# Linear attention and a Mamba layer on eight cores: state sums by accumulating transposes, and decay and input of the scan in exchanged memories

## The chip, the cores and the metric

The kernel runs on the 8 cores of one Trainium2 chip, one batch element per core; the cores share nothing but the chip's memory. Times are device microseconds of the slowest core. The engines of a core are named TensorE (PE in the rows, its weight loads PEld), VectorE (DVE), ScalarE (ACT), GpSimd (POOL) and SyncE (SP), which here only issues DMAs.

## The reference

Two layers on x of 512 tokens x 512 features per batch element. The first is linear attention with a conditioned output:

```
xn = ln(x); q = softmax(xn@Wq + bq, features of a head); k = softmax(xn@Wk + bk + mask, tokens)
v = (xn@Wv + bv) * mask; y = q @ (k^T v);  x1 = x + silu(ln(y)*(1+scale) + shift) @ W_out + b_out
```

The second is a Mamba layer on x1 with 1024 channels and 16 states:

```
xz = modulated_ln(x1) @ in_proj.T;  x_in, z = split(xz)
u  = silu(causal_conv4(x_in))
dt_r, B, C = split(u @ x_proj.T);   dt = softplus(dt_r @ dt_proj.T + bias);   A = -exp(A_log)
for each token t:
    h[d,n] = h[d,n] * exp(dt[t,d]*A[d,n]) + dt[t,d]*u[t,d]*B[t,n]
    y[t,d] = sum_n h[d,n]*C[t,n]
out = x1 + gate * (((y + u*D) * silu(z)) @ out_proj.T)
```

All in fp32.

## The kernel before

The change lies in the recurrence, which takes the time from about 135 us to the end. Channels lie on partitions, tokens along the free axis. The 1024 channels are 8 channel tiles c of 128 (CT); the 16 states of a tile are 8 units k of two states each (UN, NU = 2), so a unit is a block of 128 x 2 x 512 and there are 64 units u = 8c + k. Each unit runs through four engines, in programs written out by hand with semaphores as the only order between them:

- ScalarE (L625): two exponentials exp(dt * A) of 128 x 511 into the decay, a ring of two in PSUM (`dA`, banks of `bankA`). The first token's decay is zeroed once, so that one scan runs over both states. Exponentials of u wait for scan u-2.
- VectorE (L820, `times_b`): dtu * B into `work[u % 8]` in SBUF, one 128 x 1024 product. `dtu` = dt * u of the tile (L807, `make_dtu`) lies in PSUM, B (`b_bc`) in SBUF, each of its rows spread over all partitions by DMA.
- VectorE (L871): the scan h = h * decay + input, in place in `work`. From u = 5 (`SCAN_FIRST`) on, the product of u+1 is issued ahead of the scan of u; before that, behind it.
- GpSimd (L964): `work` times C, in place.
- TensorE (L486): the sum over states, as products with the identity, two of 128 x 512 per unit, accumulated in one PSUM bank (`ybank`) over a channel tile. A product in fp32 is two passes in the trace.

A product waits for the sum of u-8 (ring of eight). Once in a tile VectorE takes the sum out of the bank and adds u*D (L825, `finish_y`, at k = 3 of the next tile), and the next tile's first sum waits for that. GpSimd then multiplies by silu(z) (L955, `gate`), folds the gate into a row block of the output weights (L966) and adds the two halves of softplus (L949, `add_dt`).

Between the units the engines have further work. TensorE has jobs that use two PSUM banks in turn (`jobbank`): D, dt of a tile; Z, a tile of z; A and M, products of finished channel tiles with the output weights (four and two tiles deep), which VectorE adds to x (L831, `add_o`). All jobs of a list `BEHIND[c]` run behind tile c's last sum, D at k = 4. The last products (B0, B1 and `late_o`, L469) fill o banks near the end; the very last unit isn't summed by TensorE but by VectorE in two halves (L881 to L890). L893 adds the result to x.

B and C are written to a scratch tensor (`bc_d`) and come back as 14 DMAs of 512 KB (L260), in the order C0, B2, C1, B3, ... C5, B7, C6, C7. B of the first two units does not come by DMA: TensorE spreads their four rows into `bankA` (L461, `first_b`), and VectorE (L838) and ScalarE (L612, L629) copy them into `b_bc`.

Of the kernel before, what the change touches and what calls it, by code (L numbers as in the profile page):

```python
# [9 lines left out]
ALU = mybir.AluOpType  # L10
# [11 lines left out]
def build(nc, d):  # L22
# [13 lines left out]
    WR = 8  # L36
    DTS = 3
    assert (TT, DT, CT, XP) == (4, 4, 8, 96)
# [11 lines left out]
    with ctx:  # L50
# [22 lines left out]
        soft = sb("soft", 128)  # L73
        nkmax, ksum, rksum = soft[:, 0:4], soft[:, 4:8], soft[:, 8:12]
# [18 lines left out]
        def place(name, n, skip=0):  # L93
# [18 lines left out]
        w_xp = tiled(place("w_emb", CT * XP, CT * D), CT)  # L112
        w_dt = place("w_emb", DI, CT * (D + XP))[0:R]
        W2 = CT * (D + XP) + DI
        assert W2 + 2 * NU * T <= 2 * DT * C

# [10 lines left out]
        work = [tiled(a, NU) for a in [place("w_gate", NU * T, w * NU * T) for w in range(5)]  # L127
                + [place("bq", NU * T), place("w_emb", NU * T, W2), place("w_emb", NU * T, W2 + NU * T)]]
        assert len(work) == WR
# [7 lines left out]
        dA = [bankA[:, 0:NU, :], bankA[:, NU:2 * NU, :]]  # L137

        first_b = [bankA[:, n, :] for n in range(2 * NU)]
# [8 lines left out]
        def in_half(bank, half, m):  # L148
# [11 lines left out]
            "sz_done", "filled0", "filled1", "evacuated0", "evacuated1", "bcd_stored", "b_mm", "first_b_low", "first_b_mid", "first_b_high", "o_mm", "o_done", "out_stored")}  # L160
# [10 lines left out]
        BEHIND = [["Z2"], ["Z3"], ["Z4", "Z5"], ["Z6", "Z7"], ["A0", "A1"], ["A2", "A3"], ["M2", "M3"], []]  # L171
        D_AT, LAST_O = 4, ["B0", "B1"]
        number = {n: k for k, n in enumerate(FIRST + [n for c in range(CT) for n in ([f"D{c + 2}"] if c + 2 < CT else []) + BEHIND[c]] + LAST_O)}
# [4 lines left out]
        def products(name):  # L178
            return {"P": CT, "Z": DT, "D": 1, "A": HALF, "M": MIDDLE - HALF}[name[0]]
# [25 lines left out]
        LATE_O_AT = (4, 5)  # L205
        SCAN_FIRST = 5
# [11 lines left out]
        def _(sp_):  # L218
# [39 lines left out]
            for part, g in [pg for g in range(2, NG) for pg in (("C", g - 2), ("B", g))] + [("C", NG - 2), ("C", NG - 1)]:  # L258
                bc, first, s = (b_bc, 0, b_in) if part == "B" else (c_bc, N, c_in)
                sp_.dma_start(bc[:, g * GN:(g + 1) * GN, :],  # L260
                              bc_rows[:, (first + g * GN) * T:(first + (g + 1) * GN) * T].to_broadcast([P, GN * T])).then_inc(s[g], 16)
# [8 lines left out]
        def _(pe):  # L270
# [115 lines left out]
            def run(name, ks):  # L386
# [8 lines left out]
                for k in ks:  # L395
# [3 lines left out]
                    elif name[0] == "D":  # L399
                        c = int(name[1])  # L400
                        mm = pe.matmul(out, w_dt[:, c * P:(c + 1) * P], xd[0:R, :], **ends)
                    elif name[0] in "AM":
# [56 lines left out]
            for n in range(2 * NU):  # L459
                row = ident[0:XP, R + n:R + n + 1].to_broadcast([XP, P])  # L460
                pe.matmul(first_b[n], row, xd[0:XP, :], start=True, stop=True).then_inc(S["b_mm"], 1)  # L461
            run("D1", [0])
# [7 lines left out]

            for c in range(CT):
                for k in range(UN):
                    u = c * UN + k
                    if k == 0 and c:
                        pe.wait_ge(S["y_raw"], c)
                    elif k == 0:
                        pe.wait_ge(*is_evacuated("D0"))
                    if u == LAST - 1:
                        for t in (0, 1):
                            late_o(t, MIDDLE)  # L480
                        pe.wait_ge(S["bx_done"], LAST + 1)
                        late_o(2, MIDDLE)
                    if u < LAST:
                        pe.wait_ge(S["hc_done"], u + 1)
                        for n in range(NU):
                            mm = pe.matmul(ybank, ident[:, :], work[u % WR][:, n, :],  # L486
                                           start=(k == 0 and n == 0), stop=(u in (LAST - 1, c * UN + UN - 1) and n == NU - 1))
                        mm.then_inc(S["reduced"], 1)
# [7 lines left out]
                for name in BEHIND[c]:  # L496
                    run(name, range(products(name)))

            pe.wait_ge(S["scanned"], LAST)
# [5 lines left out]
        def _(act):  # L505
# [104 lines left out]
            act.wait_ge(S["b_mm"], 2)  # L610
            act.wait_ge(S["ada_done"], 2 * DT)
            act.activation(b_bc[:, 1, :], bankA[:, 1, :], ACT.Identity).then_inc(S["first_b_mid"], 1)  # L612

            for c in range(CT):
                for k in range(UN):
# [3 lines left out]
                    if u < len(dA):  # L619
                        act.wait_ge(S["dA_zeroed"], u + 1)  # L620
                    else:
                        act.wait_ge(S["scanned"], u - len(dA) + 1)
# [4 lines left out]
                    if u == 0:  # L627
                        act.wait_ge(S["b_mm"], 2 * NU)
# [4 lines left out]
                    if c == 0 and 1 <= k < 5:  # L633
                        softplus(1, k - 1)
# [385 lines left out]
```

## Time and profile before

| | |
|---|---|
| median of 3 runs | 396.19 us (396.15 to 396.4) |
| profiled execution, span of the slowest core (core 2) | 384.9 us; no time of its own is given beside it |
| spans of the 8 cores | 378.7 to 384.9 us |
| TensorE busy | 306.0 us, 79% |
| VectorE busy | 332.8 us, 86% |
| ScalarE busy | 181.2 us, 47% |
| GpSimd busy | 229.4 us, 60% |

A span runs from the first to the last instruction of a core. Busy shares are means over stages with different limits; what bounds a stage is read from that stage. In the rows below, L12 is a line of the kernel before, `[1.26 <-X]` the idle time of an engine ahead of an instruction and what ended it, and PEclk the granted TensorE clock as a share of full speed (1.00 is 2.4 GHz, 0.50 is 1.2 GHz).

### The profile page before, as it was taken

The numbers are of one execution on the slowest core, as the hardware profiler recorded it, in microseconds if no ns is written. First come the engines' busy times: TensorE is split into PE (matmuls) and PEld (weight loads), VectorE is DVE, ScalarE is ACT, GpSimd is POOL, SyncE is SP. The second block draws the span as 40 slices with busy tenths as digits, with TensorE's granted clock in tenths as the row PEclk, the third lists the DMA queues.
The fourth block names the chain that finished last, engine by engine and source line by source line (L and its number), as shares of the span: only waits on it lengthen the run. The fifth ranks groups of instructions, "written<-read, shape, count | busy, mean of one in ns | idle before, by whom it ended". The sixth has DMA issues, their size and how long they took to land.

```text
span 384.9 us, 2928 instructions; the slowest of 8 cores (378.7 to 384.9 us)
## 1 busy us (share of the span) xinstructions
PE 306.0 (79%) x914; PEld 157.9 (41%) x914; DVE 332.8 (86%) x340; ACT 181.2 (47%) x324; POOL 229.4 (60%) x129
## 2 busy tenths in 40 slices
PE   6999797699499985485866869869869759666995
PEld 2788686357477421122322324324224224222341
DVE  4799962867796587799999999999999999998976
ACT  3635837521256575136566436575665345332210
POOL 2397339215500026568879878877977967966640
PEclk9999899899699999889999999999999999978899
DMA  7999999300000767910000000000000000000002
GB/s 193 328 332 297 306 314 354 114 0 2 0 3 0 224 106 255 337 67 0 2 0 0 0 0 1 0 2 0 0 1 0 0 0 2 0 0 0 1 0 109
DMA packets 6337, 32.23 MB, mean 84 GB/s; under 512 B 721, under 2 KB 849, under 8 KB 4274
## 3 DMA queue, kind: packets, MB, share of 16 engines
q1 hardware_dynamic: 6176, 31.92, 26.2%
q10 hardware_dynamic: 146, 0.13, 0.2%
q8 instruction: 7, 0.11, 0.1%
q14 instruction: 8, 0.07, 0.1%
HBM read 30.93 MB, written 1.11 MB: 83 GB/s over the span
## 4 chain that ended last, share of the span: by engine, by line
DVE 35%; PE 24%; issue 17%; DMA 12%; ACT 4%; POOL 4%; SPq 2%; DVEq 0%; ACTq 0%; POOLq 0%
DVE arena L871 15%; DVE arena L820 12%; DMA w_inx<-in_w_inx 5%; DMA arena<-bc_d 5%; PE bankA L374 4%; PE bankA L289 4%; PE bankB L330 4%; PE bankB L486 2%; POOL winx_lo L931 2%; ACT bankA L625 2%; PE bankA L283 2%; PE bankB L469 2%; POOL arena L964 2%; SPq L260 2%; PE bankB L398 2%
## 5 line engine op out<-in xcount | busy, mean ns | idle before, releaser
L964 POOL TENSOR_TENSOR arena<-arena 128x1024 f32<-128x1024 f32 x63 | 150.9, 2395 | 69.4 <-DVE arena L871 44.0
L486 PE MATMUL bankB<-arena,ident 128*128 128x512 f32 x252 | 127.1, 640 | 56.8 <-POOL arena L964 48.3
L871 DVE TENSOR_TENSOR_SCAN arena<-bankA,arena 128x1024 f32<-128x1024 f32 x64 | 146.0, 2282 | 0.1
L625 ACT ACTIVATE bankA<-arena,neg_a 128x511 f32<-128x511 f32 x128 | 83.1, 682 | 114.4 <-DVE arena L871 113.9
L486 PEld LDWEIGHTS bankB<-arena,ident 128*128 128x128 f32 x252 | 46.4, 198 | 135.7 <-POOL arena L964 81.4
L820 DVE TENSOR_TENSOR arena<-bankB,arena 128x1024 f32<-128x1024 f32 x64 | 77.4, 1209 | 6.1 <-DMA arena<-bc_d 5.8
L409 PE MATMUL bankB<-arena,w_inz 128*128 128x512 f32 x64 | 29.0, 596 | 0.7 <-ACT arena L582 0.7
L672 DVE SCALAR_TENSOR_TENSOR arena<-arena 128x1024 f32<-128x1024 f32 x16 | 24.4, 1554 | 0.6 <-DVE arena L703 0.6
L791 DVE SCALAR_TENSOR_TENSOR arena<-bankA,cols,arena 128x511 f32<-128x511 f32 (+2 forms) x24 | 18.0, 748 | 7.2 <-ACT arena L569 6.5
L906 POOL TENSOR_TENSOR rstd<-mv,minus_half 128x1 f32<-128x1 f32 x12 | 7.7, 646 | 26.9 <-DVE mv L661 26.9
L409 PEld LDWEIGHTS bankB<-arena,w_inz 128*128 128x128 f32 x64 | 12.0, 190 | 16.7 <-issue 15.1
L406 PE MATMUL bankB<-arena 128*128 128x512 f32 x40 | 18.0, 602 | 0.0
L374 PE MATMUL bankA<-arena 128*128 128x512 f32 x32 | 16.0, 652 | 0.8 <-ACT arena L554 0.8
L330 PE MATMUL bankB<-arena 128*128 128x256 f32 x64 | 14.5, 389 | 0.0
L941 POOL TENSOR_TENSOR gatev<-gatev,cols 128x4 f32<-128x4 f32 x1 | 0.2, 202 | 22.5 <-ACT arena L576 22.5
L330 PEld LDWEIGHTS bankB<-arena 128*128 128x128 f32 x64 | 12.6, 199 | 1.7
L406 PEld LDWEIGHTS bankB<-arena 128*128 128x128 f32 x40 | 7.9, 198 | 10.3 <-issue 10.3
L569 ACT ACTIVATE arena<-bankA,cols 128x512 f32<-128x512 f32 x8 | 6.2, 774 | 12.4 <-PE bankA L429 8.0
L532 ACT ACTIVATE arena<-arena,soft 128x64 f32<-128x64 f32 x32 | 10.7, 336 | 1.7 <-DVE soft L722 1.7
L424 PE MATMUL bankA<-xmT_hi,winx_hi 128*128 128x256 f32 x32 | 7.0, 337 | 5.1 <-DVE xmT_hi L676 5.1
L931 POOL TENSOR_TENSOR winx_lo<-w_inx,winx_hi 128x1024 fp32r<-128x1024 f32 x4 | 9.3, 2350 | 2.9 <-ACT winx_hi L541 2.9
L928 POOL TENSOR_TENSOR arena<-arena,soft 128x512 f32<-128x512 f32 x4 | 4.1, 1044 | 10.9 <-DVE soft L731 10.9
(145 smaller groups left out, 428.5 us busy)
## 6 DMA issues: line engine op xcount, KB each, us to landing
arena<-bc_d SPq DMA_DIRECT2D x14, 512.0 KB, 15.1
arena<-in_w_emb SPq DMA_DIRECT2D x4, 1024.0 KB, 20.8
arena<-in_w_ada SPq DMA_DIRECT2D x4, 1024.0 KB, 30.2
w_inx<-in_w_inx SPq DMA_DIRECT2D x1, 2048.0 KB, 18.9
arena<-in_w_gate SPq DMA_DIRECT2D x1, 2048.0 KB, 7.6
w_inz<-in_w_inz SPq DMA_DIRECT2D x1, 2048.0 KB, 14.8
arena<-in_w_out SPq DMA_DIRECT2D x1, 2048.0 KB, 9.5
arena<-in_x SPq DMA_DIRECT2D x4, 256.0 KB, 5.8
```

What stands on the lines that cost most here:

```text
L330: mm = pe.matmul(bankB[:, m, half_of(half)], wk[:, k, m * P:(m + 1) * P], xnT[:, k, half_of(half)], start=(k == 0), stop=(k == DT - 1))
L374: mm = pe.matmul(bankA[:, t, :], sT[:, k, t * P:(t + 1) * P], wo[:, k, :], start=(k == 0), stop=(k == DT - 1))
L406: mm = pe.matmul(out, uy[:, c, t * P:(t + 1) * P], w_out[:, c, :], **ends)
L409: mm = pe.matmul(out, w_inz[:, k, c * P:(c + 1) * P], xmT[:, k, :], **ends)
L486: mm = pe.matmul(ybank, ident[:, :], work[u % WR][:, n, :], start=(k == 0 and n == 0), stop=(u in (LAST - 1, c * UN + UN - 1) and n == NU ...
L625: e = act.activation(dA[u % len(dA)][:, n, 1:T], dt[:, c % DTS, 1:T], ACT.Exp, scale=neg_a[:, s:s + 1])
L672: dve.scalar_tensor_tensor(w[:, m, :], w[:, m, :], 1.0, cond_bc, ALU.mult, ALU.mult, accum_out=out[:, m:m + 1]).then_inc(done, 1)
L791: dve.scalar_tensor_tensor(u[:, s:T], bankA[:, j % 4, 0:T - s], column("conv_w", 4 * j + 3 - s), u[:, s:T], ALU.mult, ALU.add).then_inc(S[ ...
L820: dve.tensor_tensor(work[u % WR], two, b_bc[:, NU * k:NU * (k + 1), :], ALU.mult).then_inc(S["bx_done"], 1)
L871: dve.tensor_tensor_scan(w, dA[u % len(dA)].rearrange("p n t -> p (n t)"), w, 0.0, ALU.mult, ALU.add).then_inc(S["scanned"], 1)
L931: pool.tensor_tensor(winx_lo[:, k, :], w_inx[:, k, :], winx_hi[:, k, :], ALU.subtract).then_inc(S["winx_lo"], 1)
L964: pool.tensor_tensor(work[u % WR], work[u % WR], c_bc[:, NU * k:NU * (k + 1), :], ALU.mult).then_inc(S["hc_done"], 1)
```

## The change

- The decay of a unit goes to SBUF, a ring of three (`RING_A`); its exponentials wait for scan u-3.
- The products dtu * B go to PSUM, a ring of two (`inputs`, the banks where the decay was). The product of u+1 waits for scan u-1. The scan reads SBUF (decay) and PSUM (input) and writes `work` in SBUF, now a ring of five; it waits for the sum of u-5. The product of u+1 is ahead of the scan of u from the first unit on.
- The first two units' B rows stay where TensorE spread them, and the products overwrite them in place, with a copy of dtu in SBUF. As `b_bc` lacks them then, two DMAs (B0, B1) follow at the end of the 14.
- In tiles 0 to 6 the state sum is made by transposes that accumulate: eight of 128 x 128 per unit, four token blocks of two states, all into `ybank`. ScalarE copies the transposed sum to SBUF (`yT_sb`, at k = 4 of the next tile), TensorE turns it back in four transposes (job Y, k = 4), and `finish_y` reads it from the job bank at k = 6 (k = 5 in the last tile). The last tile keeps the products with the identity.
- TensorE issues the sum of unit u-3 (`LAG`) at step u. The long jobs Z, A and M of a tile no longer stand behind the tile before it but are split into halves over k = 0 to 3 of the tile; D moves from k = 4 to 7, B0 and B1 from 4, 5 to 6, 7. The additions move to k = 3 and 5, gate(c) to k = 7 (5 in the last tile). In the tail the sums of the last two summed units come behind three late products.

```diff
-    WR = 8
+    WR = 5
+    RING_A, RING_B = 3, 2
+    LAG = 3
...
-        dA = [bankA[:, 0:NU, :], bankA[:, NU:2 * NU, :]]
+        inputs = [bankA[:, 0:NU, :], bankA[:, NU:2 * NU, :]]
...
-        BEHIND = [["Z2"], ["Z3"], ["Z4", "Z5"], ["Z6", "Z7"], ["A0", "A1"], ["A2", "A3"], ["M2", "M3"], []]
+        LONG = [[], ["Z2"], ["Z3"], ["Z4", "Z5"], ["Z6", "Z7"], ["A0", "A1"], ["A2", "A3"], ["M2", "M3"]]
+        Y_AT, D_AT, LAST_O = 4, 7, ["B0", "B1"]
...
-        EVACUATE_Z_AT, ADD_O_AT, ADD_MIDDLE_AT = (5, 6), (5, 6), (2, 3)
-        FINISH_AT, GATE_Y_AT = 3, [7] + [4] * (CT - 1)
+        EVACUATE_Z_AT, ADD_O_AT = (4, 6), (3, 5)
+        EVACUATE_Y_AT = 4
+        FINISH_AT, GATE_Y_AT = [6] * (CT - 2) + [5], [7] * (CT - 2) + [5]
...
+            def reduce(u):
+
+                c, k = u // UN, u % UN
+                if k == 0 and c:
+                    pe.wait_ge(S["yT_sb"], c)
+                elif k == 0:
+                    pe.wait_ge(*is_evacuated("D0"))
+                pe.wait_ge(S["hc_done"], u + 1)
+                for n in range(NU):
+                    if c < CT - 1:
+                        for t in range(TT):
+                            mm = pe.matmul(ybank[:, t * P:(t + 1) * P], work[u % WR][:, n, t * P:(t + 1) * P], ident[:, :], is_transpose=True,
+                                           start=(k == 0 and n == 0 and t == 0), stop=(k == UN - 1 and n == NU - 1 and t == TT - 1))
+                    else:
+                        mm = pe.matmul(ybank, ident[:, :], work[u % WR][:, n, :], start=(k == 0 and n == 0), stop=(u == LAST - 1 and n == NU - 1))
+                mm.then_inc(S["reduced"], 1)
...
+            for t in (0, 1):
+                late_o(t, MIDDLE)
+            pe.wait_ge(S["bx_done"], LAST + 1)
+            late_o(2, MIDDLE)
+            for u in range(LAST - LAG + 1, LAST):
+                reduce(u)
...
+                    if u >= RING_A:
+                        act.wait_ge(S["scanned"], u - RING_A + 1)
                     for n in range(NU):
                         s = c * N + NU * k + n
-                        e = act.activation(dA[u % len(dA)][:, n, 1:T], dt[:, c % DTS, 1:T], ACT.Exp, scale=neg_a[:, s:s + 1])
+                        e = act.activation(dA[u % RING_A][:, n, 1:T], dt[:, c % DTS, 1:T], ACT.Exp, scale=neg_a[:, s:s + 1])
...
+            def times_b(u):
+
+                c, k = u // UN, u % UN
+                out = inputs[u % RING_B]
+                if u < FIRST_B:
+                    dve.wait_ge(S["b_mm"], NU * (u + 1))
+                    two = dtu_sb.rearrange("p (a t) -> p a t", a=1).to_broadcast([P, NU, T])
+                    dve.tensor_tensor(out, out, two, ALU.mult).then_inc(S["bx_done"], 1)
+                    return
                 dve.wait_ge(S["dtu_done"], c + 1)
...
+                dve.wait_ge(S["scanned"], u - RING_B + 1)
                 two = dtu.rearrange("p (a t) -> p a t", a=1).to_broadcast([P, NU, T])
-                dve.tensor_tensor(work[u % WR], two, b_bc[:, NU * k:NU * (k + 1), :], ALU.mult).then_inc(S["bx_done"], 1)
+                to = NU * k
+                dve.tensor_tensor(out, two, b_bc[:, to:to + NU, :], ALU.mult).then_inc(S["bx_done"], 1)
...
+                    if u < LAST:
+                        times_b(u + 1)
                     dve.wait_ge(S["bx_done"], u + 1)
                     dve.wait_ge(S["a_ready"], u + 1)
-                    dve.tensor_tensor_scan(w, dA[u % len(dA)].rearrange("p n t -> p (n t)"), w, 0.0, ALU.mult, ALU.add).then_inc(S["scanned"], 1)
-                    if u < SCAN_FIRST:
-                        times_b(0, k + 1)
+                    if u >= WR:
+                        dve.wait_ge(S["reduced"], u - WR + 1)
+                    flat = lambda a: a.rearrange("p n t -> p (n t)")
+                    dve.tensor_tensor_scan(flat(work[u % WR]), flat(dA[u % RING_A]), flat(inputs[u % RING_B]), 0.0, ALU.mult, ALU.add).then_inc(S["scanned"], 1)
```

## Rows read from the trace of the kernel before

**Rows 1.** Cores: span, mean granted clock.
```profile
core 2: 384.9 us, clock 0.960
...
core 7: 383.0 us, clock 0.951
```

**Rows 2.** Busy time by engine in the recurrence (stretch, length, busy, clock, DMA share, GB/s).
```profile
210.00:372.00 162.00, 129.40 (x273) 50.81 (x274) 160.02 (x108) 76.88 (x115) 127.11 (x62) 0.97 0.00 0
```

**Rows 3.** Waits of VectorE from 110 us on: total us, times, longest.
```profile
DVE arena L820 <- DMA arena<-bc_d: 5.8, 3, 2.5
...
DVE arena L888 <- PE bankB L486: 3.5, 1, 3.5
...
DVE arena L831 <- PE bankB L406: 1.7, 1, 1.7
```

**Rows 4.** Timeline of VectorE, 110 to 176 us: start, us, instruction.
```profile
134.85 0.69 DVE L841 TENSOR_TENSOR arena<-arena 128x512 f32<-128x512 f32 x1
...
140.26 1.20 DVE L820 TENSOR_TENSOR arena<-bankB,arena 128x1024 f32<-128x1024 f32 x1
141.50 2.29 DVE L871 TENSOR_TENSOR_SCAN arena<-bankA,arena 128x1024 f32<-128x1024 f32 x1
...
154.16 1.23 DVE L820 TENSOR_TENSOR arena<-bankB,arena 128x1024 f32<-128x1024 f32 x1 [1.99 <-DMA arena<-bc_d]
...
161.35 1.22 DVE L820 TENSOR_TENSOR arena<-bankB,arena 128x1024 f32<-128x1024 f32 x1 [2.52 <-DMA arena<-bc_d]
...
168.00 0.68 DVE L807 TENSOR_TENSOR bankB<-arena 128x512 f32<-128x512 f32 x1
168.71 1.23 DVE L820 TENSOR_TENSOR arena<-bankB,arena 128x1024 f32<-128x1024 f32 x1
169.85 2.28 DVE L871 TENSOR_TENSOR_SCAN arena<-bankA,arena 128x1024 f32<-128x1024 f32 x1
172.05 1.20 DVE L820 TENSOR_TENSOR arena<-bankB,arena 128x1024 f32<-128x1024 f32 x1
173.16 2.28 DVE L871 TENSOR_TENSOR_SCAN arena<-bankA,arena 128x1024 f32<-128x1024 f32 x1
175.36 1.20 DVE L820 TENSOR_TENSOR arena<-bankB,arena 128x1024 f32<-128x1024 f32 x1
```

**Rows 5.** The scratch tensor's DMAs: issue duration min/median/max, first and last start; landing.
```profile
L260 SPq DMA_DIRECT2D arena<-bc_d x14: 339/622/1769, 135.4 to 145.2; - x14
...
DMA to landing us min/median/max: 3.9/14.9/21.3
```

**Rows 6.** Timeline of TensorE, transposes near 55 us and near the start.
```profile
55.20 1.91 PE L305 MATMUL bankA<-ident,arena 128*128 128x128 f32 x16
...
11.23 2.10 PE L297 MATMUL bankA<-ident,arena 128*128 128x128 f32 x8 [0.35 <-DVE arena L666]
```

**Rows 7.** Timeline of VectorE in the last tile and the tail.
```profile
354.17 0.72 DVE L825 SCALAR_TENSOR_TENSOR arena<-arena,cols,bankB 128x512 f32<-128x512 f32 x1
354.81 0.69 DVE L831 TENSOR_TENSOR arena<-bankB,arena 128x512 f32<-128x512 f32 x1
355.41 1.22 DVE L820 TENSOR_TENSOR arena<-bankB,arena 128x1024 f32<-128x1024 f32 x1
...
366.47 4.47 DVE L871 TENSOR_TENSOR_SCAN arena<-bankA,arena 128x1024 f32<-128x1024 f32 x2
...
376.25 0.42 DVE L888 TENSOR_TENSOR arena<-arena,bankB 128x256 f32<-128x256 f32 x1 [3.54 <-PE bankB L486]
```

**Rows 8.** Timeline of TensorE in the tail: late products.
```profile
369.97 4.46 PE L469 MATMUL bankB<-arena 128*128 128x512 f32 x10
```

**Rows 9.** Timeline of GpSimd in the tail: a gate and a multiplication by C.
```profile
364.52 1.27 POOL L955 TENSOR_TENSOR arena<-arena 128x512 f32<-128x512 f32 x1
...
368.84 2.35 POOL L964 TENSOR_TENSOR arena<-arena 128x1024 f32<-128x1024 f32 x1 [0.74 <-DVE arena L871]
```

**Rows 10.** Busy time by engine, columns as in rows 2, in the stretch at half clock.
```profile
341.90:348.70 6.80, 5.75 (x7) 1.85 (x6) 6.60 (x4) 2.77 (x5) 4.83 (x3) 0.50 0.00 0
```

More of the change, by code:

```diff
@@ L111, in build @@
         w_out = tiled(place("w_emb", CT * D), CT)
[L112 to L115, printed above, removed]
+        w_dt = place("w_emb", DI, CT * D)[0:R]
+        W2 = CT * D + DI
+        w_xp = tiled(place("w_emb", CT * XP, W2), CT)
+        assert W2 + 2 * T + 2 * NU * T <= 2 * DT * C
+        dA = [tiled(a, NU) for a in (place("w_emb", NU * T, W2 + 2 * T), decay_1[:, :], place("w_emb", NU * T, W2 + 2 * T + NU * T))]
         wq_hi = tiled(part("wq_hi", WD, "w_inx"), DT)
@@ L126, in build @@
         uy = tiled(place("xn", CT * T), CT)
-        work = [tiled(a, NU) for a in [place("w_gate", NU * T, w * NU * T) for w in range(5)]
-                + [place("bq", NU * T), place("w_emb", NU * T, W2), place("w_emb", NU * T, W2 + NU * T)]]
-        assert len(work) == WR
+        work = [tiled(place("w_gate", NU * T, w * NU * T), NU) for w in range(WR)]
+        yT_sb, dtu_sb = place("bq", T), place("bv", T)
         dt, xd = tiled(place("ekT", DTS * T), DTS), place("att", T)
@@ L257, in _ @@
             bc_rows = d["bc_d"].rearrange("n t -> (n t)").rearrange("(a m) -> a m", a=1)
-            for part, g in [pg for g in range(2, NG) for pg in (("C", g - 2), ("B", g))] + [("C", NG - 2), ("C", NG - 1)]:
-                bc, first, s = (b_bc, 0, b_in) if part == "B" else (c_bc, N, c_in)
-                sp_.dma_start(bc[:, g * GN:(g + 1) * GN, :],
+            later = range(FIRST_B, UN)
+            for part, g in ([pg for i, k in enumerate(later) for pg in (("C", i), ("B", k))] + [("C", g) for g in range(len(later), NG)]
+                            + [("B", k) for k in range(FIRST_B)]):
+                bc, to, first, s = (b_bc, g, 0, b_in) if part == "B" else (c_bc, g, N, c_in)
+                sp_.dma_start(bc[:, to * GN:(to + 1) * GN, :],
                               bc_rows[:, (first + g * GN) * T:(first + (g + 1) * GN) * T].to_broadcast([P, GN * T])).then_inc(s[g], 16)
@@ L401, in run @@
                         mm = pe.matmul(out, w_dt[:, c * P:(c + 1) * P], xd[0:R, :], **ends)
+                    elif name[0] == "Y":
+                        pe.wait_ge(S["yT_sb"], int(name[1]) + 1)
+                        mm = transposes(out, [yT_sb[:, t * P:(t + 1) * P] for t in range(TT)])
                     elif name[0] in "AM":
@@ L473, in _ @@
                     u = c * UN + k
[L474 to L488, printed above, removed]
+                    if u >= LAG:
+                        reduce(u - LAG)
+                    if k // 2 < len(LONG[c]):
+                        name = LONG[c][k // 2]
+                        half = products(name) // 2
+                        run(name, range(half * (k % 2), half * (k % 2 + 1)))
+                    if k == Y_AT and c:
+                        run(f"Y{c - 1}", [0])
                     if k == D_AT and c + 2 < CT:
```

88 lines of the change are left out of this document (35 added, 53 removed).

## The prediction

> **What bounds the kernel now.** First the spans of the cores: core 2 is the slowest with 384.9 us, core 7 follows with 383.0 [rows 1]. The median of the timed runs is 396.19 us, 11.3 above the span of the profiled execution; no time of its own is shown for that execution, so I take 11.3 us as what lies around its span and carry it over unchanged. Next the busy time by stretch: from 210 to 372 us VectorE is busy 160.02 of 162.00 us, GpSimd 127, TensorE 129, ScalarE 77 [rows 2]. So in the recurrence VectorE is the bound, and mostly through one instruction, the scan of L871, 64 of them at 2.28 us [rows 4]. What VectorE still waits for from 110 us on [rows 3]: three waits for the rows of B in the first channel tile (5.8 us), one wait of 1.7 for TensorE's product M3 (L406, added at L831), and one of 3.5 at the tail, for the state sum in PSUM. ScalarE does not stand among them: the ring of two for the decay costs VectorE nothing today, so a ring of three has nothing to give back there. Only the order on VectorE, the opening and the tail can move the time.
>
> **Steady state: the new wait.** Per unit VectorE now does the dtu-B product (L820) and the scan: 3.31 us from product to product (172.05 to 175.36), 1.11 from product to scan and 2.20 from scan to product [rows 4]. The scan lasts 2.28, so the product starts 0.08 us before the scan is over: nothing in it waits on that scan, since it writes another of eight buffers. After the change the product of unit u+1 writes one of only two PSUM inputs, which scan u-1 has just read, and waits for `scanned` of exactly the instruction ahead of it on its own engine. What such a wait costs the trace shows three times. The product at 168.71 waits for dtu, which ends at 168.68: a gap of +0.03 in place of -0.08, so 0.11. The scan at 141.50 waits for its product of 140.26: 1.24 instead of 1.11, so 0.13. And after a product that waited, the scan comes after 1.14 (168.71 to 169.85) instead of 1.11, so 0.03 more [rows 4]. I take 0.12 + 0.03 = 0.15 us per product that directly follows its scan. Behind the waiting product stand on VectorE the next scan, and behind that GpSimd's multiplication by C and TensorE's sum: nothing covers it.
>
> The skill speaks against this: "VectorE: DVE Perf Modes", section "The DRAIN you can't avoid", has chained VectorE instructions cost the same with a semaphore after each as with one at the end, so that sems need not be counted. By it this term is zero. The rows do not agree (0.03 behind a wait, -0.08 without); I keep the rows, and the Trainium skill's rule gets its own rival below.
>
> How many: products are issued in steps u = 8 to 62, 55 of them, in channel tiles 1 to 7. The wait is covered where another VectorE instruction lies between scan and product: dtu for the next tile (6 steps), finish_y (7), the additions of A0 to A3 and M2 (5; M3's shares its step with finish_y). 55 - 18 = 37, and one more in tile 0 behind its last DMA wait: 38 x 0.15 = 5.7 us. Ends: 38 x 0.11 = 4.2; above, 38 x 0.18 = 6.8 if the landing in PSUM adds what separates the longest and the shortest row; below, zero.
>
> **Where operands lie.** The scan reads decay from SBUF and input from PSUM instead of the reverse, the product writes PSUM instead of SBUF. No row has the first. Near rows of 512 elements: into PSUM 0.68 (L807), SBUF to SBUF 0.69 (L841) [rows 4], PSUM and SBUF into SBUF 0.72 and 0.69 (L825, L831) [rows 7]. I take zero; +-0.02 on 64 scans gives +-1.3 us for the range. ScalarE's exponentials into SBUF and its seven new copies of the state sum hide behind its idle half [rows 2].
>
> **Opening.** The copies of the first B rows to SBUF go; a second dtu in SBUF and in-place products come. From the sum at 134.85 (0.69): dtu in SBUF to 136.2, product 0 to 137.4, dtu in PSUM to 138.1, product 1, scan 0 from about 139.2, where it now starts at 138.1. With the products always ahead of the scans, product 4 still waits for its DMA until 154.16, a wait of 1.99 now. From there scan 3, product 5 and scan 4 take 1.14 + 2.31 + 1.14 + 2.28 = 6.9 and end at 161.0, just short of 161.35, where product 6 has its rows [rows 4]. So the 1.1 us lost at the start are hidden by the B transfers; uncovered they would cost 1.1 plus 0.15 for each of four products. Two transfers are new, B0 and B1 for tile 1. SP issued the 14 by 145.2 at a median of 0.62 us each, and the slowest took 21.3 from issue to landing [rows 5], so the last lies in SBUF by 166.5. The two new ones queue behind; four transfers of the same size fall between the arrival at 161.35 and that end, 1.3 us each. B0 by 167.8, B1 by 169.1; needed at 168.8 and 172.3. Zero; at the mean spacing of all 14 (31 us, 2.2 each) it would be 168.7 and 170.9, still zero. Upper end 1 us.
>
> **TensorE in tiles 0 to 6.** A unit's sum was four passes (two products of 128x512, 0.43 each). Now it is eight transposes: 16 took 1.91 us, 0.12 each; the slow ones near the start 2.10 for 8, 0.26 [rows 6]. So 0.95 us, at worst 2.1, both under VectorE's 3.4. Accumulating transposes have no row; these two are my bounds and 0.95 my value. A ring of five lets scan u wait for sum u-5, made four units earlier. The bank is now emptied by ScalarE at k=4 (waits for scan 8c+1, then 1.3 of exponentials and 0.6): sum 8c starts some 2.8 us late, against a slack of about 10. The product jobs wait for gates too: the second half of M2 for GpSimd's gate(5), 3.7 us behind scan 55; its addition comes behind scan 58, 10.3 later. M3 likewise, now at k=5 instead of k=3. So the 1.7 us wait for M3 goes, even at the half clock that caused it (0.50 granted from 341.9 to 348.7) [rows 10]. -1.7 on core 2, whose row it is; core 7 is not known to have it from any row, so I leave its 383.0 as it is.
>
> **Tail.** Call E the end of scan 61. By the durations of [rows 7] (finish 0.64, addition 0.60, product to scan 1.13) the last scan ends at E+5.65, and VectorE needs the sum 1.75 later, as now (372.7, where its wait begins, against 370.94), at E+7.4. GpSimd: multiplication 61 to E+2.4, gate(6) 1.27 to E+3.65, multiplication 62 to E+6.0 [rows 9]. TensorE waits for gate(6) from E+1.8, then does three late products (6 passes, 2.6: ten took 4.46 [rows 8]), sums 61 and 62 (8 passes, 3.4) and ends at E+9.75 with its pipeline. VectorE idles 2.35 in place of 3.54 [rows 7]: -1.2. The moved late products (k=6, 7 instead of 4, 5) end at E+1.8, before that gate. Ends: 0 and -2.
>
> **Sum.** Core 2: 384.9 + 5.7 - 1.7 - 1.2 = 387.7. Core 7: 383.0 + 5.7 - 1.2 = 387.5. Slowest 387.7, plus 11.3: 399.0 us, +0.7%. Its own range is 397.2 to 401.0.
>
> **Rivals.**
> 1. *The wait is free* (0.17). For it: the rule above, and that a product with its wait long satisfied costs nothing. Against it: three intervals in [rows 4]. Then core 2 has 382.0 and core 7 381.8: 393.3 us, faster.
> 2. *The wait costs about half* (0.10), 0.07 each, because only the -0.08 overlap is lost: 2.7 instead of 5.7, 396.0 us: no change.
> 3. *TensorE at half clock in the tail* (0.11). With transposes TensorE's busy time in the stretch of [rows 2] falls by some 0.8 us for each of about 45 units, from 129 to about 93 of 162 us, and half clock is granted in this kernel at times even now [rows 10]. From gate(6) on there are 14 passes, 0.43 each; all at half clock add 6.0 us, 405 us; one stretch of 3.4 us (half of that in [rows 10]) adds 1.7, 400.7. It decides once TensorE enters the late products slow. Against it: direct sums, no transposes, in the last tile. In tiles 1 to 6 the half clock costs nothing, by the slacks above. "TensorE: Matmul & The Clock Gate", part on PE-mode transpose, in the Trainium skill, says that transposes do not engage the full clock as matmuls do; it would make this rival likelier, though no row of accumulating transposes exists here.
>
> **How the numbers follow.** Forecast 0.62, rivals 0.17, 0.10, 0.11. A change of less than 0.2% (0.8 us) cannot be told from none. Faster: rival 1 and a tail of rival 2, 0.20. Same: most of rival 2, 0.09. Slower: the rest, 0.71. The range goes to rival 2 below and the first step of rival 3 above: 395.5 to 402.0; rival 1 stays out.
>
> **What would show it.** VectorE from product to product 3.46 us where nothing lies between, scan to product 2.31 instead of 2.20; a tile of 28.5 to 28.8 instead of 27.9. No wait at L831's successor; the tail wait near 2.4. The waits on B in tile 0 still there, and product 6 at the same time. Wrong is the forecast if the period stays 3.31, if B0 makes product 8 wait, or if the granted clock falls behind 365 us.

## The result, and the profile after

The changed kernel takes 401.42 us (median of 4 runs, 400.43 to 401.94) against 396.29 for the kernel before in the same session (4 runs, 396.15 to 396.43). The medians differ by 5.1 us (a ratio of 1.013); the ratio on record is 1.0158, 95% interval 1.0116 to 1.0201, which is 4.6 to 8.0 us. Ratios with an interval are formed of the fast runs alone (in some runs a part of the cores shows a lower clock and the time is longer), medians of all runs, so the two need not match. The forecast was slower by 2.8 us, at 399.0. The direction holds, the size does not; that 401.42 still lies inside the stated range of 395.5 to 402.0 is luck, as that upper end came from a half clock in the tail that did not occur.

In TensorE's clock the two profiled executions are not alike, and this has to be known before spans are compared: ahead of the recurrence the changed kernel ran it at 0.81 on every core, the kernel before at 0.96 on core 2. So I compare parts of the span. First the cores of the changed kernel (span, mean granted clock):

```profile
core 1: 399.7 us, clock 0.794
...
core 4: 392.6 us, clock 0.784
...
core 6: 399.7 us, clock 0.781
```

The two windows below are those of core 6, ahead of the recurrence and inside it: stretch, length, busy time and count of PE, PEld, DVE, ACT and POOL, clock, DMA share, GB/s.

```profile
20.00:60.00 40.00, 40.00 (x174) 34.19 (x173) 32.60 (x47) 22.08 (x83) 24.87 (x17) 0.81 0.88 299
185.00:365.00 180.00, 123.38 (x496) 79.97 (x495) 176.35 (x115) 95.49 (x141) 139.04 (x67) 0.75 0.00 1
```

VectorE is still the bound: 176.35 of 180 us busy. Its timeline in tile 2 on the same core (start, duration, instruction, idle time before it) shows the new rhythm:

```profile
211.16 1.23 DVE L850 TENSOR_TENSOR bankA<-bankB,arena 128x1024 f32<-128x1024 f32 x1
212.30 2.28 DVE L897 TENSOR_TENSOR_SCAN arena<-decay,bankA 128x1024 f32<-128x1024 f32 x1
214.69 1.23 DVE L850 TENSOR_TENSOR bankA<-bankB,arena 128x1024 f32<-128x1024 f32 x1
215.82 2.28 DVE L897 TENSOR_TENSOR_SCAN arena<-arena,bankA 128x1024 f32<-128x1024 f32 x1
...
232.11 0.72 DVE L856 SCALAR_TENSOR_TENSOR arena<-arena,cols,bankB 128x512 f32<-128x512 f32 x1
232.75 1.23 DVE L850 TENSOR_TENSOR bankA<-bankB,arena 128x1024 f32<-128x1024 f32 x1
...
236.08 0.67 DVE L833 TENSOR_TENSOR bankB<-arena 128x512 f32<-128x512 f32 x1
236.79 1.23 DVE L850 TENSOR_TENSOR bankA<-bankB,arena 128x1024 f32<-128x1024 f32 x1
...
391.04 0.42 DVE L912 TENSOR_TENSOR arena<-arena,bankB 128x256 f32<-128x256 f32 x1 [2.67 <-PE bankB L504]
```

From product to product it is now 3.53 us (211.16 to 214.69) where [rows 4] have 3.31 (172.05 to 175.36). The scan, now with its decay in SBUF (`decay` and `arena` in the rows) and its input in PSUM, still lasts 2.28. What has grown is the step from scan to product: 2.39 (212.30 to 214.69; the mean is 2.38) instead of 2.20. The product used to start 0.08 us before the scan's end and now starts 0.11 after it. Where another instruction lies between, as finish_y at 232.11, nothing is added: the product comes 0.08 before its end as ever.

The trace also shows what stands in the gap. A wait on a semaphore can be a record of its own, named EVENT_SEMAPHORE, on VectorE's instruction queue (DVEq). L847 is the wait on `scanned`; in the window from 214 to 215 us of the same core (count, duration in ns, first and last start):

```profile
L847 DVEq EVENT_SEMAPHORE  x1: 21/21/21, 214.6 to 214.6; - x1
```

The scan ends at 214.58, this wait starts at 214.6 (0.04 later in the trace) and takes 0.02, and the product starts at 214.69. The product's wait on `dtu_done`, written ahead of it in the source, has no record of its own: the product's record carries it. Note that the idle time ahead of the product carries no bracket, so it stands in no table of waits. It is seen only by subtracting starts. The tail's wait is 2.67 against 3.54 in [rows 7].

Splitting the span on every core at the starts of scan 8 and scan 63 gives the sizes:

| kernel | scan 8 to scan 63 | scan 63 to the end | cores |
|---|---|---|---|
| before | 193.7 us | 16.3 us | all but 2 and 3, which have the wait for M3 and 195.5 and 195.4 |
| changed | 201.2 us | 15.4 us | all |

So the touched part is 7.5 us longer in the recurrence and 0.9 shorter behind it: +6.6 us, inside the interval of the measured ratio.

### The profile page after: what moved, and what is told of

The parts are those of the page before. It is cut to its first block, busy times and chain, and to the rows that moved or that the text cites. A ratio compares the mean times of both kernels' runs of the same rounds, so it can differ in the third digit from the quotient of the medians.

```text
span 399.7 us, 3500 instructions; the slowest of 8 cores (392.6 to 399.7 us)
## 1 busy us (share of the span) xinstructions
PE 309.1 (77%) x1166; PEld 203.9 (51%) x1166; DVE 341.8 (86%) x341; ACT 184.5 (46%) x329; POOL 230.3 (58%) x129
## 3 DMA queue, kind: packets, MB, share of 16 engines
HBM read 31.98 MB, written 1.11 MB: 83 GB/s over the span
## 4 chain that ended last, share of the span: by engine, by line
DVE 34%; PE 34%; issue 18%; DMA 6%; POOL 4%; SPq 2%; ACT 1%; DVEq 0%; POOLq 0%; ACTq 0%
DVE arena L897 25%; DMA arena<-bc_d 5%; PE bankA L384 4%; PE bankA L299 4%; PE bankB L340 4%; DVE bankA L850 4%; POOL arena L988 4%; PE bankB L504 2%; PE bankB L408 2%; PE bankB L299 2%; PE bankA L293 2%; SPq L270 2%; PE bankB L329 1%; PE bankA L378 1%; PE bankA L437 1%
## 5 line engine op out<-in xcount | busy, mean ns | idle before, releaser
L501 PE MATMUL bankB<-ident,arena 128*128 128x128 f32 x448 | 81.8, 344 | 61.4 <-POOL arena L988 38.2
L501 PEld LDWEIGHTS bankB<-ident,arena 128*128 128x128 f32 x448 | 68.4, 180 | 95.6 <-POOL arena L988 61.4
L897 DVE TENSOR_TENSOR_SCAN arena<-arena,bankA 128x1024 f32<-128x1024 f32 x43 | 97.8, 2277 | 0.0
L652 ACT ACTIVATE arena<-arena,neg_a 128x511 f32<-128x511 f32 x86 | 57.3, 714 | 75.2 <-DVE arena L897 74.4
L850 DVE TENSOR_TENSOR bankA<-bankB,arena 128x1024 f32<-128x1024 f32 x62 | 76.3, 1231 | 9.4 <-DMA arena<-bc_d 4.9
L897 DVE TENSOR_TENSOR_SCAN arena<-decay,bankA 128x1024 f32<-128x1024 f32 x21 | 47.8, 2277 | 0.0
L652 ACT ACTIVATE decay<-arena,neg_a 128x511 f32<-128x511 f32 x42 | 28.0, 714 | 34.0 <-DVE arena L897 34.0
L422 PE MATMUL bankB<-arena,w_inz 128*128 128x512 f32 x64 | 39.0, 742 | 0.7 <-ACT arena L615 0.7
L504 PE MATMUL bankB<-arena,ident 128*128 128x512 f32 x28 | 13.2, 600 | 1.8 <-POOL arena L988 1.3
L411 PE MATMUL bankB<-arena 64*128 64x512 f32 x14 | 13.6, 1068 | 0.0
## 6 DMA issues: line engine op xcount, KB each, us to landing
arena<-bc_d SPq DMA_DIRECT2D x16, 512.0 KB, 16.3
```

The lines of the kernel that those rows point to most:

```text
L422: mm = pe.matmul(out, w_inz[:, k, c * P:(c + 1) * P], xmT[:, k, :], **ends)
L501: mm = pe.matmul(ybank[:, t * P:(t + 1) * P], work[u % WR][:, n, t * P:(t + 1) * P], ident[:, :], is_transpose=True, start=(k == 0 and n = ...
L504: mm = pe.matmul(ybank, ident[:, :], work[u % WR][:, n, :], start=(k == 0 and n == 0), stop=(u == LAST - 1 and n == NU - 1))
L652: e = act.activation(dA[u % RING_A][:, n, 1:T], dt[:, c % DTS, 1:T], ACT.Exp, scale=neg_a[:, s:s + 1])
L850: dve.tensor_tensor(out, two, b_bc[:, to:to + NU, :], ALU.mult).then_inc(S["bx_done"], 1)
L897: dve.tensor_tensor_scan(flat(work[u % WR]), flat(dA[u % RING_A]), flat(inputs[u % RING_B]), 0.0, ALU.mult, ALU.add).then_inc(S["scanned"], 1)
```

## The experiments

Ratios are given with their 95% interval. The kernel before was timed beside each group on the same chip: 392.43 us in the session of e0, e1, e2 and e4, 390.34 in that of e7, e6, e5 and e3, 390.56 in that of e8 to e11. It varies by several us there (384.5 to 391.9 in the second), so the split above, which repeats to 0.1 us, decides on the recurrence and what lies behind it wherever both exist.

### e0: the kernel before, profiled again

No edit.

> The kernel before, unchanged, profiled beside the others. The changed kernel's profile shows the granted TensorE clock at 0.81 from 20 us on, up to the start of the recurrence, and its time lies 1.8 us above its span; the profile of before had 1.00 and lay 11.3 us above. If the lower clock belongs to the chip's condition in the timed runs, this profile shows it too, with a span near 394.5 us, 10 us of it ahead of the first scan. If the lower clock comes with the changed kernel, this profile has 1.00 ahead of the first scan again and a span near 385.

Spans of 378.9 to 392.2 us, 394.0 the time of that execution, recurrence 193.7 and 16.3 on seven cores, 195.5 on core 0, where the wait for M3 now is. Two of its cores, span and mean granted clock:

```profile
core 0: 381.2 us, clock 0.960
...
core 7: 392.2 us, clock 0.895
```

And core 7 ahead of the recurrence, in the columns of the windows above:

```profile
20.00:60.00 40.00, 40.00 (x174) 34.20 (x173) 33.45 (x48) 22.43 (x83) 24.94 (x17) 0.81 0.93 303
```

Two things follow. The kernel before also meets 0.81, here on cores 2, 3, 6 and 7; their first scan starts at 145.4 to 148.8 us, that of the cores 0, 1 and 4 with a clock of 0.96 to 1.00 at 137.1 to 137.9. So 0.81 is not peculiar to the changed kernel. And time less slowest span is 1.8 us (1.7 to 1.9), as in all of some 100 runs of this study whose spans are on record (401.53 - 399.7 in the changed kernel). The 11.3 us that I put "around the span" were 1.8 of that and 9.5 of longer spans in the timed runs; openings as slow as here would account for them. "TensorE: Matmul & The Clock Gate", Part 1, in the Trainium skill, tells of a peak-current limit that takes a whole die to 13/16 of the clock, 81.2%. The granted 0.81 has that size, but in e0 the cores 2 and 3 have it (0.81 in 20 to 60 us) while cores 0 and 1 of the same die show 0.96. Here the measurement decides: it fell on pairs of cores.

### e1: the kernel before with the wait alone

```
# before, times_b
+                if u > SCAN_FIRST:
+                    dve.wait_ge(S["scanned"], u - 1)
```

> The kernel before plus one wait: from unit 6 on the product of u+1 waits for scan u-1, the instruction ahead of it, as in the changed kernel; memories, sums and TensorE's order as before. Theory (the wait on the scan makes the change slow): scan to product 2.38 instead of 2.20 and product to scan 1.14 instead of 1.11, 3.52 instead of 3.31 us, on about 42 products that follow their scan directly: +8 us less what the 1.7 us stall hides, ratio 1.018 to 1.022. Rival (the gap comes from the product's landing in PSUM or the scan's reading it): 2.31 and 1.14, so +5 to 6 us, ratio 1.013. Rival (TensorE's clock and transposes make it slow): no change.

400.25 us against 392.43, ratio 1.0248 (1.0165 to 1.033), +7.8 between the medians. Recurrence 201.3 on seven cores, 202.7 on core 3, which has 1.2 us of the wait for M3; behind it 15.8. VectorE on core 4:

```profile
197.84 2.28 DVE L873 TENSOR_TENSOR_SCAN arena<-bankA,arena 128x1024 f32<-128x1024 f32 x1
200.22 1.23 DVE L822 TENSOR_TENSOR arena<-bankB,arena 128x1024 f32<-128x1024 f32 x1
201.36 2.28 DVE L873 TENSOR_TENSOR_SCAN arena<-bankA,arena 128x1024 f32<-128x1024 f32 x1
203.75 1.22 DVE L822 TENSOR_TENSOR arena<-bankB,arena 128x1024 f32<-128x1024 f32 x1
```

Nothing else is changed: no transpose, no exchanged memory. Two lines of wait give 2.38 from scan to product and the whole lengthening of the recurrence in the changed kernel (+7.7 here, +7.5 there). That the wait is free, or costs half, is out.

### e8: a wait one scan further back

```
# before, times_b
+                if u > SCAN_FIRST:
+                    dve.wait_ge(S["scanned"], u - 2)
```

> The kernel before plus a wait as in the run with the wait alone, but for the scan before the last one (scan u-2 for the product of u+1), which is over when the product's turn comes. Theory (only a wait that still blocks costs, the instruction for it nothing): 2.20 from scan to product, 193.7 us from scan 8 to scan 63 (195.5 on cores with the stall at the product M3). Rival (each further wait costs): 0.02 to 0.03 us a unit, 195 us or more on every core.

One run, 393.02 us; recurrence 193.6 (195.3 to 195.4 on the three cores with the wait for M3). The slowest core, 6, is one of the three, as its table of waits shows (add_o; total us, times, longest):

```profile
DVE arena L833 <- PE bankB L406: 1.7, 1, 1.7
```

The same number of waits, each satisfied when it is reached, costs nothing. The price belongs to waiting on the instruction directly ahead, not to having a wait.

The rule of the Trainium skill that I weighed in the prediction, "VectorE: DVE Perf Modes", section "The DRAIN you can't avoid", that a semaphore after each of a chain costs nothing extra, therefore does not hold between this scan and this product: e1 and e8 differ only in which scan is waited for, by 7.7 us.

### e6: the same three waits in another order

```
# changed, times_b
-                dve.wait_ge(S["dtu_done"], c + 1)
                 if c == 0 or (c == 1 and k < FIRST_B):
                     dve.wait_ge(b_in[k], 16)
                 dve.wait_ge(S["scanned"], u - RING_B + 1)
+                dve.wait_ge(S["dtu_done"], c + 1)
```

> The changed kernel with the product's waits in another order: first for its rows of B, then for scan u-1, and last for dtu, which has long been there. Waits and work are the same. The gap behind a wait was 0.03 us in the kernel before where a second, long satisfied wait stood between it and the instruction, and 0.10 in the changed kernel, where the wait for the scan is the last one. Theory (a wait that blocks costs more as the last one): scan to product 2.31 instead of 2.38, 37 times 0.07 = 2.6 us less, 198.6 us from scan 8 to scan 63. Rival (the scan's end reaches a waiting product later than another instruction's end does): 201.2 as before.

Time 397.23 against 390.34, ratio 1.029 (1.0208 to 1.0371), which does not separate it from the changed kernel repeated beside it (398.23). Recurrence: 199.0 in place of 201.2 on every core, 198.6 expected. VectorE on core 1:

```profile
188.74 2.27 DVE L897 TENSOR_TENSOR_SCAN arena<-decay,bankA 128x1024 f32<-128x1024 f32 x1
191.05 1.23 DVE L850 TENSOR_TENSOR bankA<-bankB,arena 128x1024 f32<-128x1024 f32 x1
...
205.26 0.67 DVE L833 TENSOR_TENSOR bankB<-arena 128x512 f32<-128x512 f32 x1
206.03 1.23 DVE L850 TENSOR_TENSOR bankA<-bankB,arena 128x1024 f32<-128x1024 f32 x1
```

Now the scan's gap is 0.04 (188.74 + 2.27 to 191.05, so 2.31 from start to start) and the gap behind dtu has risen to 0.10 (205.26 + 0.67 to 206.03), where the changed kernel has 0.04 at 236.08. The two have exchanged their prices with their places. A wait that blocks costs 0.10 us after the end of what it waits for if it is written last of several, and 0.03 to 0.04 if it is written first. The split holds 36 products that directly follow their scan: 36 times 0.07 less 6 times 0.06 is 2.2, and 2.1 was measured.

The traces of the two kernels show where the places differ. The product's own record carries the wait written first, `dtu_done` in the changed kernel and `scanned` here; the one written behind it is a record of its own. In e6 that one is the wait on dtu, from 190.5 to 192 us on core 1:

```profile
L847 DVEq EVENT_SEMAPHORE  x1: 21/21/21, 191.2 to 191.2; - x1
```

It belongs to the next product and is over before that one's scan ends, so nothing stands between the end of a scan and the product. In the changed kernel the wait of 0.02 us at 214.6 does, 0.04 behind the scan and 0.05 ahead of the product. So it is not the satisfied wait behind it that makes a wait cheap, as I had expected, but that it goes with the product. Why a wait of its own costs more no run shows.

### e2: the old memories with the new transposes

```
# changed: decay in PSUM (ring of 2), input in place in work (ring of 5)
-    RING_A, RING_B = 3, 2
+    RING_A, RING_B = 2, 2
-                out = inputs[u % RING_B]
+                out = work[u % WR]
-                dve.wait_ge(S["scanned"], u - RING_B + 1)
+                if u >= WR:
+                    dve.wait_ge(S["reduced"], u - WR + 1)
```

> The changed kernel with the old memories: decay in PSUM in a ring of two, product into the state buffer in SBUF (ring of five) and scan in place, so no product waits for the scan ahead of it; transposing sums, job Y, the spread jobs, the gates and the two extra DMAs stay. Theory: 3.31 us per unit again, so 38 x 0.21 = 8 us below the changed kernel, 393.5 us, 0.7% faster than before, through the tail (0.9 to 1.2 us) and the missing wait for M3 (0 to 1.7). Rival (transposes and the lower clock cost the time): it stays at 399 to 401 us.

398.45 against 392.43, ratio 1.0184 (1.0123 to 1.0244); recurrence 198.6 to 200.7. The expectation, 393.5 us, was missed. The period is 3.31 again, but the table of VectorE's waits of core 0 (total us, times, longest) shows what I had not counted:

```profile
DVE arena L855 <- PE bankB L501: 3.5, 5, 0.8
...
DVE arena L855 <- PE bankB L504: 1.9, 1, 1.9
DVE arena L855 <- issue: 1.3, 2, 0.7
```

In place, the product itself needs the buffer of `work`, and is issued a whole step ahead of the scan; with a ring of five the sum of u-5 isn't always through. In the changed kernel a product doesn't touch `work`, and so a ring of five is enough; but the product then has one of only two inputs in PSUM, and has to wait for the scan. The exchange of memories and the short ring can't be judged apart.

### e5: ring of eight

```
# e2, and
-    WR = 5
+    WR = 8          # the three further buffers in free SBUF
```

> The changed kernel with the old memories (decay in PSUM, ring of two; product and scan in the state buffer in SBUF), now with eight state buffers. With five, products waited for the sum of u-5: five waits of 0.7 and one of 1.9 us. Theory: all of them go, scan 8 to scan 63 takes 193.7 us as in the kernel before, 15.5 lie behind scan 63, and with the spread jobs it is 0.8 us faster than before, ratio 0.998. Rival (transposes or the half clock delay the sums further): waits for the sums stay, 195 to 199 us.

391.84 (387.91 to 393.7) against 390.34, ratio 1.014 (1.0023 to 1.0257). Recurrence 195.0 to 196.5, so most of the 7.5 us is back, though not the 193.7 that was expected. What is left is one wait, here on core 0 in TensorE's and VectorE's rows and in the busy times of that stretch (clock 0.50):

```profile
357.99 3.78 PE L505 MATMUL bankB<-arena,ident 128*128 128x512 f32 x4 [3.65 <-ACT arena L662]
...
365.04 0.60 PE L284 MATMUL bankB<-ident,arena 128*128 128x128 f32 x4
...
365.68 0.75 DVE L862 SCALAR_TENSOR_TENSOR arena<-arena,cols,bankB 128x512 f32<-128x512 f32 x1 [2.37 <-PE bankB L284]
...
357.99:361.77 3.78, 3.78 (x5) 1.71 (x6) 3.78 (x3) 1.30 (x2) 2.44 (x2) 0.50 0.00 0
```

TensorE idled 3.65 us for ScalarE's copy of the sum, then needed 3.78 us for four passes that take 1.93 in the same kernel at 363.27. The four turned-back blocks of Y6 at 365.04 are late, and finish_y with them. By the difference of 3.78 and 1.93, some 1.9 of the 2.4 us of the wait are this half clock, the rest the late copy.

### e3: sums by the identity again, everything else as changed

```
# changed, reduce
-                    if c < CT - 1:
+                    if False:
```

The turn back becomes a product with the identity too, and each tile's last sum closes its accumulation.

> The changed kernel with its sums in tiles 0 to 6 as two products with the identity per unit again, in place of eight transposes, and job Y as one product with the identity; the path over ScalarE, the job list and all waits stay. Theory (transposes cost nothing on the path): scan 8 to scan 63 in 201.2 us and 15.4 behind, as in the changed kernel, with the granted clock in the recurrence back near 0.97 from about 0.67. Rival (the half clock costs time): shorter by over 0.5 us.

One run: 400.0 us, recurrence 201.1 to 201.2, behind it 15.4, the same as the changed kernel. The window of the recurrence on core 2:

```profile
185.00:365.00 180.00, 142.76 (x291) 55.81 (x292) 176.35 (x115) 95.58 (x142) 139.10 (x68) 0.94 0.00 0
```

TensorE is busy 142.76 instead of the 123.38 us of core 6 in the changed kernel (142.8 to 149.5 against 121.0 to 128.9 over the eight cores), at a granted 0.94 instead of 0.75, and VectorE's 176.35 is the same to the hundredth. The transposes save TensorE time that nobody waits for and bring a lower clock that nobody waits for either.

### e4: a third input, in SBUF

```
# changed
-    RING_A, RING_B = 3, 2
+    RING_A, RING_B = 3, 3          # two inputs in PSUM, one in SBUF
```

> The changed kernel with three inputs for the scan: the two in PSUM and a third in SBUF, so that a product waits for the scan before the last one. Theory: no product follows its scan late any more, 393.5 us, unless the scans of the SBUF input (every third, two SBUF operands) and GpSimd's multiplications slow each other: those scans or multiplications up to 0.4 us longer, 21 times, then 394 to 401 us. Rival (transposes, clock): 399 to 401 us.

419.59 against 392.43, the slowest of all, and above the expected 394 to 401: recurrence 216.1. With one more buffer the wait is satisfied in time, and on core 4 the next product after a scan comes 2.19 later (212.53 to 214.72): landing in PSUM costs nothing. But every third scan now reads both operands from SBUF. GpSimd and VectorE on core 4:

```profile
202.94 2.36 POOL L993 TENSOR_TENSOR arena<-arena 128x1024 f32<-128x1024 f32 x1 [0.73 <-DVE arena L902]
...
204.55 2.90 DVE L902 TENSOR_TENSOR_SCAN arena<-arena 128x1024 f32<-128x1024 f32 x1
...
215.12 2.35 POOL L993 TENSOR_TENSOR arena<-arena 128x1024 f32<-128x1024 f32 x1
215.83 3.78 DVE L902 TENSOR_TENSOR_SCAN arena<-arena 128x1024 f32<-128x1024 f32 x1
```

These scans last 2.90 and 3.78 us instead of 2.28. Less the usual 2.28 they would start at 204.55 + 2.90 - 2.28 = 205.17 and 215.83 + 3.78 - 2.28 = 217.33, each 0.13 or 0.14 ahead of GpSimd's end at 205.30 and 217.47: they stand still for about as long as GpSimd works beside them. The 19 such scans from scan 8 on last 2.9 to 3.8 us on this core, 22.5 more than 19 of 2.28, and that is the whole way from 193.6 to 216.1. So in this kernel the scan is better off with one operand in PSUM. The row agrees with "SBUF — State Buffer", section "Who interferes with whom", in the Trainium skill, that a VectorE instruction with two SBUF inputs contends with a GpSimd instruction that reads SBUF.

### e7: the changed kernel again

No edit.

> The changed kernel once more, beside the others on one chip. The recurrence (scan 8 to scan 63) lasts 201.2 us on every core and 15.4 lie behind scan 63, against 193.7 and 16.3 of the kernel before: +6.6 us, ratio 1.017, wherever the opening is slow by the granted clock. If the change itself made the opening slow (rival: its transposes draw the clock of 0.81), its opening is at 0.81 on all eight cores again, while the kernel before has it on some, and the ratio comes out above 1.02.

398.23 (394.98 to 401.23) against 390.34, a ratio of medians of 1.020 where 1.017 was expected. Recurrence 201.1 to 201.2 and 15.4, as in the first profile of the changed kernel. The mean clock is 0.78 to 0.80 on cores 0 and 1 alone, 0.82 to 0.85 on the others, so the change does not of itself bring 0.81 to all cores. Whether it brings it more often is open: here and in e6 the medians stand further above the kernel before than the split (7.9 and 6.9 us against 6.6 and 4.6), and what the split leaves over lies in the openings.

### e9, e10, e11: the waits that are left

e9 is the kernel before with B's transfers issued ahead of most of C's and GpSimd's addition for dt of tile 1 earlier; e10 is e5 with the sum copied out a step earlier; e11 is e10 with e9's order.

```
# e9, DMA order: C0 B2 C1 B3 ...  ->  B2 B3 C0 B4 C1 ...
-                    if c + 1 < CT and k == ADD_DT_AT + (c == 0):
+                    if c + 1 < CT and k == (2 if c == 0 else ADD_DT_AT):
# e10
-        EVACUATE_Y_AT = 4
+        EVACUATE_Y_AT = 3
```

> The kernel before with the 14 transfers in the order B2, B3, C0, B4, C1, B5, C2, B6, C3, B7, C4 to C7, so that B6 is the 8th and not the 10th, and with the sum of softplus of tile 1 on GpSimd at k = 2 instead of 4 in tile 0, as C4 now comes later. Theory (in tile 0 VectorE waits only for B): its 2.0 to 5.8 us of waits there go, the time from the softplus sum to scan 8 falls from 35.3 to 39.7 us to about 34, the whole by 2 to 4 us, ratio 0.990 to 0.995. Rival (C late holds up GpSimd and thereby dt of tile 1 or the sums): waits appear at dtu of tile 1, no gain.

> The changed kernel with the old memories and eight state buffers, and ScalarE's copy of the transposed sum at k = 3 instead of 4. With a decay ring of two ScalarE's step 4 comes a unit later than in the changed kernel; TensorE stood idle for it, fell to half clock, took 3.8 us for one unit's sum in the last tile and made finish_y wait 2.4 us. Theory: that wait goes, scan 8 to scan 63 in 193.7 to 194.2 us, 15.6 behind, 0.5 us below the kernel before. Rival (half clock in the last tile whatever the copy does): the wait stays above 1.5 us.

> The changed kernel with old memories, eight state buffers, ScalarE's copy at k = 3, and the transfers with B first (B0 and B1 still last), softplus of tile 1 at k = 2. Theory: the gains add, 2 to 4 us at the opening and 0.5 us after it: ratio 0.988 to 0.994 against the kernel before. Rival (B0, now behind, is not there for tile 1, as VectorE reaches it earlier): a wait for its DMA at product 8 takes part of it back, ratio near 0.998.

e9: 389.80 against 390.56 (13 and 23 runs), ratio 0.9986 (0.9917 to 1.0056). The DMA waits of VectorE in tile 0 shrink from the 5.8 us of [rows 3] to 0 to 1.2, the wait for M3 is gone on every core (193.6 on all), and the way from VectorE's first instruction for dt of tile 0 (L835) to scan 8 is 33.6 to 35.4 us instead of 35.3 to 39.7. That gain of some 2 us in the trace is not resolved in the time; the expected ratio was 0.990 to 0.995.

e10: recurrence 193.6 on all cores and 15.6 behind it, together 0.7 less than before; the wait for Y6 is gone. Its time, 393.67, ratio 1.018 (1.0051 to 1.0309), does not follow the split: it is four runs, and in each of them two or more cores have a mean clock of 0.80 or less where the others have 0.83 to 0.86. e11: 391.54 over 12 runs, ratio 1.0068 (1.0000 to 1.0136) where 0.988 to 0.994 was expected, with the same 193.6 and 15.6. On seven cores VectorE idles 1.1 to 2.7 us ahead of product 8, which the forecast had feared for the change: it waits for B0, whose transfer now comes last. On core 0, where the last part of B0 lands at 165.25 and the product starts at 165.33:

```profile
DVE arena L856 <- issue: 1.9, 1, 1.9
```

No version beats the kernel before by more than the spread of its times.

## Why the prediction was right or wrong

- **What bounds it: right.** VectorE, 176.35 of 180 us; only its order moved the time.
- **The new wait: mechanism right, term mis-sized, and this is the step that failed.** I took 0.12 + 0.03 = 0.15 us per product. Measured is 0.18 from scan to product (2.38 for 2.20) and 0.03 more to the scan (1.14 for 1.11): 0.21. The second half was right, the first was 0.18 instead of 0.12. My rows for it, 168.71 behind dtu and 141.50 behind its product [rows 4], both blocked on the wait written first, which costs 0.03 after the end of the instruction ahead; the wait on `scanned` is written last and costs 0.10 (e6). The count was right: 37 in tiles 1 to 7, 36 of them between scan 8 and scan 63, and 7.5 / 36 = 0.21. The 5.7 us should have been 7.5 in the split alone, above my upper end of 6.8.
- **The credit for M3: right in kind, open in the sum.** The wait did go, on every core. Which core sets the end of a timed run, and whether it has the 1.7 us, no timed run shows. In the four profiles with the order of the kernel before, the slowest core has the wait three times (core 2 in the first, core 3 in e1, core 6 in e8) and lacks it once (core 7 in e0).
- **"11.3 us around the span": wrong.** It is 1.8. It fell out of the forecast only because a difference was added to a median. That also means that the four runs of the kernel before at about 396.2 had spans of about 394.4, by 9.5 longer than the profiled one; whether 0.81 stood on all their cores no profile of them shows, so that part stays open.
- **Tail: right in kind.** The wait is 2.67 instead of the forecast 2.35, and the part behind scan 63 shorter by 0.9 in place of 1.2.
- **Operand places and landing: zero, right.** The scan lasts 2.28 us in both forms; the product behind a scan comes 2.19 later in e4, into PSUM.
- **Opening: about zero, within 1 us.** From the sum of dt to the first scan it is 4.4 us on every core instead of 3.2 to 3.5, the 1.1 that were forecast. From that sum to scan 8 it is 36.0 us on average (33.3 to 38.6, five profiles with the changed opening) against 35.2 (32.3 to 39.4, four with the opening of before), so the transfers of B hide nearly all of it, but not certainly all. Product 8 of the changed kernel doesn't wait for B0.
- **TensorE in tiles 0 to 6, and rival 3.** The granted clock fell to a mean of 0.74 to 0.77 on the eight cores (185 to 365 us), and it cost nothing, as argued; in the tail it was 0.96 to 1.00. Rival 3 fell. TensorE's busy time fell by about 20 of 180 us (e3 against the changed kernel), where I had worked out 36 of 162, without the lower clock. Rivals 1 and 2, a wait that is free or costs half, fell in e1.

With the measured sizes the same sum gives 384.9 + 7.5 - 1.8 - 0.9 = 389.7 for core 2 and 383.0 + 7.5 - 0.9 = 389.6 for core 7: +4.8 us, 401.0, where 401.42 was measured. Without the credit for M3 it gives +6.6 and 402.8. The ratio's 4.6 to 8.0 us holds both; the openings, in which the cores of one run differ by 7 us, are too uneven to decide.

## What to carry to other kernels

On an engine that is the bound, count the instructions that wait for the one directly ahead of them on the same engine: each costs the lost overlap and a gap, here 0.18 us after a scan of 2.28, and the table of waits does not show it. A ring one buffer longer (e4), or another instruction in between, makes it free; if neither can be had, write the wait that will block first and those that are already satisfied behind it, which leaves 0.11 (e6). A new buffer has a price of its own, though: in SBUF it cost more than the wait (e4). And before time is carried from a profile to a median, compare time less slowest span in several runs, and take the clock of the opening into account.

## What the runs showed of the hardware that was not expected

- The order of an instruction's waits changes its start by 0.07 us (e6: 2.31 instead of 2.38 behind the scan, 0.10 instead of 0.04 behind dtu). The wait written first goes with the instruction, one written behind it is a record of its own, of 0.02 us.
- TensorE's granted clock of 0.81 ahead of the recurrence falls on pairs of cores and changes from execution to execution (cores 2, 3, 6, 7 in e0; all eight in the changed kernel's first profile; 0 and 1 alone in e7). On these cores of e0 the recurrence starts 7 to 12 us later than on cores 0, 1 and 4, more than the effect that was to be measured.
- With transposes in place of 128x512 products the granted clock of the recurrence is 0.75 instead of 0.94, with TensorE's busy time still falling from 142.76 to 123.38 of 180 us (e3 against the changed kernel).
- A scan with both operands in SBUF lasts 2.9 to 3.8 us instead of 2.28 beside GpSimd's multiplications (e4).
